# Layers 0 and 2 of a transformer tower: reordered embedding, sparse attention with stationary values, one fused output and quantised-linear stage, and projections of five passes

## The diff under test

- Embedding: the range reduction and the sines are made one batch ahead, the matmuls that add the gathered rows no longer wait for the sines, and the weight reduction on ScalarE comes behind the first sines. The halvings of the first eight tiles are updated on VectorE, with one tile of the eight counted there (three before) and seven on ScalarE.
- Sparse attention: the values are the weights and the probabilities move, 512 columns at a time. GpSimd adds the probabilities of the four key tiles, a matmul with ones sums them over the partitions, ScalarE copies the transposed result out, and TensorE turns it back. Maxima and exponentials take both heads in one instruction. GpSimd alone updates the bounds of all four columns; for the last batch VectorE owns two columns and GpSimd two, each of these in a chain of its own.
- Output projection and quantised linear are one stage; the hidden state between them stays in SBUF, and copies of turned tiles are ScalarE's.
- Dense attention of layer 2: the three products of the split projection over 2 x 96 rows (six passes) become five passes over 128 rows; the tail of 64 rows stands twice, once as high and once as low part.

```diff
...
+    def share(b, i):
+
+        return 1 if i % TB == TB - 1 and (b < B - 2 or i < NQ - LAG) else 2
...
+                def add_up(j, k):
+
+                    pool.wait_ge(s_p, TB * j + k + 1)
+                    if k == 1 and j >= 2:
+                        pool.wait_ge(s_sd, j - 1)
+                    if k > 1:
+                        pool.wait_ge(s_sum, 3 * j + k - 1)
+                    to, pr = total[:, j % 2], prob[:, j % 2]
+                    pool.tensor_tensor(to, pr[:, :, 0, :] if k == 1 else to, pr[:, :, k, :], ALU.add).then_inc(s_sum, 1)
...
                 def halve(b, i):
 
+                    u = b % 2
+                    now, then = (wide, half) if i % 2 == 0 else (half, wide)
+                    left, right = slice(0, share(b, i)), slice(share(b, i), TB)
+                    pool.wait_ge(s_cd, b * SPLITS + i + 1)
+                    c.mark(pool.tensor_scalar(take[:, u, left], cnt[:, u, left], w["K"][:], None, ALU.is_ge))
+                    pool.wait_ge(s_ca, b * SPLITS + i + 1)
+                    c.link(pool.tensor_scalar(take[:, u, right], cnt[:, u, right], w["nK"][:], None, ALU.is_le))
+                    c.link(pool.tensor_tensor(take[:, u], take[:, u], now[:, u], ALU.mult))
+                    c.link(pool.tensor_tensor(lo[:, u], lo[:, u], take[:, u], ALU.add))
                     if i < SPLITS - 1:
+                        c.link(pool.tensor_tensor(mid[:, u], lo[:, u], then[:, u], ALU.add))
                         pool.sem_inc(s_mid, 1)
+                        c.mark(pool.tensor_scalar(now[:, u], then[:, u], 0.5, None, ALU.mult))
...
+                def halve_last(t, i):
+
+                    u = (B - 1) % 2
+                    at = slice(t, t + 1)
+                    counted, moved = ((s_ca2, s_mid2), (s_ca3, s_mid3))[t - 2]
+                    pool.wait_ge(counted, i + 1)
+                    c.link(pool.tensor_scalar(take[:, u, at], cnt[:, u, at], w["nK"][:], wide[:, u, at], ALU.is_le, ALU.mult))
+                    c.link(pool.tensor_scalar(lo[:, u, at], lo[:, u, at], take[:, u, at], None, ALU.add))
+                    if i < SPLITS - 1:
+                        c.link(pool.tensor_scalar(mid[:, u, at], wide[:, u, at], 0.5, lo[:, u, at], ALU.mult, ALU.add))
+                        pool.sem_inc(moved, 1)
...
                 for j in range(NJ):
                     b, n = divmod(j, NPAIR)
                     for g in range(TB):
+                        if g >= 1:
+                            add_up(j, g)
                         at = halving_at(j, g)
                         if at is not None:
                             if at[1] == 0:
                                 begin(at[0])
                             halve(*at)
...
-                def values(j, head, t):
+                def values(j, k):
 
                     b, n = divmod(j, NPAIR)
-                    if t == 0:
-                        pe.wait_ge(s_p, 2 * (TB * j + TB - 1) + head + 1)
+                    pe.wait_ge(s_p, TB * j + k + 1)
+                    if k == 0:
                         wait_v(8 * (b + 1))
                         if j >= 1:
-                            pe.wait_ge(s_o, 2 * (j - 1) + head + 1)
-                    for k in range(TB):
-                        m = pe.matmul(ps_o[:, head, t * V1:(t + 1) * V1], prob[:, j % 2, head, k, t * P:(t + 1) * P],
-                                      v[:, b % 2, k, 2 * n + head, :], start=(k == 0), stop=(k == TB - 1))
-                    if t == TB - 1:
+                            pe.wait_ge(s_ev, j)
+                    for head in range(2):
+                        m = pe.matmul(ps_o[bank(head), 0, :], v[:, b % 2, k, 2 * n + head, :], prob[:, j % 2, head, k, :],
+                                      start=(k == 0), stop=(k == TB - 1))
+                    if k == TB - 1:
                         m.then_inc(s_pv, 1)
 
+                def sums(j):
+
+                    pe.wait_ge(s_sum, 3 * (j + 1))
+                    if j >= 1:
+                        pe.wait_ge(s_o, j)
+                    for t in range(TB):
+                        for head in range(2):
+                            at = (2 * t + head) * DH
+                            n = min(P, S - at)
+                            m = pe.matmul(ps_o[:, 1, at:at + n], total[:, j % 2, head, t * P:(t + 1) * P],
+                                          one[:, 0:n], start=True, stop=True)
+                    m.then_inc(s_sd, 1)
+
+                def turn(j):
+
+                    pe.wait_ge(s_ev, j + 1)
+                    pe.wait_ge(s_rinv, j + 1)
+                    for t in range(TB):
+                        m = pe.transpose(ps_o[:, 1, t * P:(t + 1) * P], outT[:, t * P:(t + 1) * P], ident[:])
+                    m.then_inc(s_tr, 1)
...
                 def exponentials(j, t):
-                    for head in range(2):
-                        act.wait_ge(s_st, 2 * (TB * j + t) + head + 1)
-                        if t == 0 and j >= 2:
-                            act.wait_ge(s_pv, 2 * (j - 2) + head + 1)
-                        act.activation(prob[:, j % 2, head, t, :], ps_s[:, head], ACT.Exp, scale=DH ** -0.5).then_inc(s_p, 1)
+                    act.wait_ge(s_st, 2 * (TB * j + t) + 2)
+                    if t == 0 and j >= 2:
+                        act.wait_ge(s_sd, j - 1)
+                    act.activation(prob[:, j % 2, :, t, :], ps_s[:], ACT.Exp, scale=DH ** -0.5).then_inc(s_p, 1)
+
+                def take_out(j):
+
+                    act.wait_ge(s_pv, j + 1)
+                    if j >= 1:
+                        act.wait_ge(s_tr, j)
+                    act.activation(outT[:], ps_o[:, 0], ACT.Copy).then_inc(s_ev, 1)
...
                 def maximum(j, t):
-                    for head in range(2):
-                        dve.wait_ge(s_mx, 2 * (TB * j + t) + head + 1)
-                        if t == 0 and j >= 2:
-                            dve.wait_ge(s_sh[j % 2], 16 * 8 * (j // 2))
-                        dve.tensor_reduce(nmax[:, j % 2, head, t:t + 1], ps_m[:, head], AX.X, ALU.max,
-                                          negate=True).then_inc(s_nm, 1)
-
-                def normalise(j, head):
+                    dve.wait_ge(s_mx, 2 * (TB * j + t) + 2)
+                    if t == 0 and j >= 2:
+                        dve.wait_ge(s_sh[j % 2], 16 * 8 * (j // 2))
+                    dve.tensor_reduce(nmax[:, j % 2, :, t], ps_m[:], AX.X, ALU.max, negate=True).then_inc(s_nm, 1)
+
+                def invert(j):
+
+                    dve.wait_ge(s_sd, j + 1)
+                    if j >= 1:
+                        dve.wait_ge(s_o, j)
+                    dve.reciprocal(rinv[:], ps_o[:, 1].rearrange("p (n d) -> p n d", d=DH)[:, :, 0]).then_inc(s_rinv, 1)
...
+                def halve_last(i):
+
+                    u = (B - 1) % 2
+                    at = slice(0, 2)
+                    c.mark(count_at(B - 1, 0))
+                    c.link(count_at(B - 1, 1))
+                    c.link(dve.scalar_tensor_tensor(take[:, u, at], cnt[:, u, at], w["K"][:], wide[:, u, at],
                                                     ALU.is_ge, ALU.mult))
...
+    PASSES = ((0, 0), (1, 0), (0, 1), (2, 2), (3, 3))
...
+                    pool.tensor_copy(xs[:, u, 0], xT[:, u, 0]).then_inc(s_xs, 1)
+                    pool.tensor_copy(xs[:, u, 2], xT[:, u, 1]).then_inc(s_xs, 1)
+                    pool.wait_ge(s_xs, 5 * b + 2)
+                    pool.tensor_tensor(xs[:, u, 1], xT[:, u, 0], xs[:, u, 0].bitcast(F32), ALU.subtract).then_inc(s_xs, 1)
+                    pool.wait_ge(s_xs, 5 * b + 3)
+                    pool.tensor_copy(xs[0:TAIL, u, 3], xT[0:TAIL, u, 1]).then_inc(s_xs, 1)
+                    pool.wait_ge(s_xs, 5 * b + 4)
+                    pool.tensor_tensor(xs[TAIL:P, u, 2], xT[TAIL:P, u, 1], xs[TAIL:P, u, 2].bitcast(F32),
...
                 def product(out, cols, u, s_done):
 
 
-                    for k in range(KC):
-                        rows = XROWS[k]
-                        pe.matmul(out, Wh[0:rows, k, cols], xh[0:rows, u, k, :], start=(k == 0), stop=False)
-                        pe.matmul(out, Wh[0:KP, k, cols], xl[0:KP, u, k, :], start=False, stop=False)
-                        m = pe.matmul(out, Wl[0:rows, k, cols], xh[0:rows, u, k, :], start=False, stop=(k == KC - 1))
+                    for n, (i, k) in enumerate(PASSES):
+                        m = pe.matmul(out, Wm[:, k, cols], xs[:, u, i, :], start=(n == 0), stop=(n == len(PASSES) - 1))
                     m.then_inc(s_done, 1)
...
+def output_quant_stage(nc, A, att_d, thr_d, w_d, bias, h_in, h_out):
...
+                def cut(b):
+                    dve.wait_ge(s_x[b], 32)
                     for t in range(TB):
+                        dve.wait_ge(s_abs, 2 * b + t // 2 + 1)
+                        at = a[:, b % NA, t, :]
+                        dve.scalar_tensor_tensor(at, ax[:, b % 2, t, :], thr[:, b % NA, t:t + 1], at,
```

(194 more changed lines are left out.)

712 lines of the change are left out of this document (312 added, 400 removed).

## The program it belongs to

```
# embedding
h = layer_norm(word[ids] + seg + posi + modal + time2vec(age) + time2vec(delay) + npi)

# layer 0 attention: 12 heads of 64, rows sparsified at a quantile, ternary weights
def _sparsify(x, sparsity):
    thr = quantile(abs(x), sparsity, axis=-1)
    return where(abs(x) >= thr, x, 0)
qkv  = _sparsify(layer_norm(layer_norm(h)), s) @ ternary(w_qkv).T
attn = softmax(q @ k.T * 64**-0.5)           # per head
h    = h + _sparsify(attn @ v, s) @ ternary(w_out).T + b_out

# layer 0 feed-forward: quantised linear
x8 = clip(round(layer_norm(h) / 0.02), -128, 127)
h  = h + (x8 @ weight_int8) * 0.02 * 0.01 + bias

# layer 2 attention: 12 heads of 64, dense
qkv = layer_norm(h) @ qkv_w.T + qkv_b
h   = h + softmax(q @ k.T / 8) @ v @ proj_w.T + proj_b
```

## Where the time went without the edit

| | us |
|---|---|
| time before, median of 3 | 4570.19 (4560.44 to 4574.15) |
| profiled execution, time / span | 4546.58 / 4544.8 |
| TensorE busy, share of the span | 3447.9 (76%) |
| VectorE, ScalarE, GpSimd busy | 2600.7, 1774.1, 1614.6 |
| embedding: the eight sine activations begin | 47.5 to 254.3 |
| embedding: last counts of the halvings begin | 425 |
| sparse attention: first and last value product | 501.2, 1412.9 |
| sparse attention: last count begins | 1533.9 |
| output projection: begins, last store issued | 1539.5, 1668.9 |
| quantised linear: first load, last store issued | 1674.0, 1774.6 |
| dense attention: first projection, last output product | 2610.1, 3435.5 |

### One profiled run, no edit

The page is one execution under the profiler, slowest core; times in us unless marked ns, Lnnn a source line. Parts: engine busy times, 40 slices in busy tenths (PEclk is TensorE's granted clock), DMA queues, the critical chain, the costliest instruction groups (busy, mean ns, idle before and its releaser), DMA issues. The chain is left out here.

```text
span 4544.8 us, 59854 instructions
## 1 busy us (share of the span) xinstructions
PE 3447.9 (76%) x19578; PEld 2767.2 (61%) x19578; DVE 2600.7 (57%) x6482; ACT 1774.1 (39%) x3727; POOL 1614.6 (36%) x2676
## 2 busy tenths in 40 slices
PE   3420899999994253996999499999995956796795
PEld 2310687777773252885888355555554856796694
DVE  5677478888895466444343456666663267326221
ACT  3577367777785410221222133333330321332221
POOL 5866112333322102442110235555452234546223
PEclk8665898888895685886999699999996965895897
DMA  4101000000000242001220300000003410761443
GB/s 100 50 22 40 9 19 19 19 16 18 19 15 15 101 146 74 15 15 56 63 63 18 95 4 12 12 12 14 12 8 114 127 46 20 203 198 54 138 138 91
DMA packets 308906, 250.68 MB, mean 55 GB/s; under 512 B 135447, under 2 KB 272427, under 8 KB 308203
## 3 DMA queue, kind: packets, MB, share of 16 engines
q1 hardware_dynamic: 248848, 186.38, 14.9%
q10 hardware_dynamic: 49008, 38.54, 2.8%
q0 software_dynamic: 10752, 22.03, 1.8%
HBM read 168.55 MB, written 77.91 MB: 54 GB/s over the span
## 5 line engine op out<-in xcount | busy, mean ns | idle before, releaser
L743 ACT ACTIVATE l0a_junk<-l0a_ax,l0a_mid 128x768 bf16<-128x768 f32 x480 | 444.1, 926 | 169.9 <-POOLq L44 169.5
L661 PEld LDWEIGHTS l0a_ps_o<-l0a_v,l0a_prob 128*128 128x128 f32 x3072 | 418.3, 214 | 25.4 <-issue 16.7
L661 PE MATMUL l0a_ps_o<-l0a_v,l0a_prob 128*128 128x65 f32 x3072 | 417.1, 295 | 0.0
L1273 ACT ACTIVATE l2a_prob<-l2a_ps_s 128x512 f32<-128x512 f32 x384 | 208.5, 595 | 412.6 <-PE l2a_ps_s L1160 412.6
L1046 POOL TENSOR_TENSOR l2a_total<-l2a_total,l2a_prob 128x512 f32<-128x512 f32 x192 | 240.8, 1278 | 161.2 <-ACT l2a_prob L1273 161.2
L1321 DVE TENSOR_REDUCE l2a_nmax<-l2a_ps_m 128x1 fp32r<-128x512 f32 x384 | 243.5, 676 | 93.7 <-PE l2a_ps_m L1139 92.7
L802 DVE TENSOR_REDUCE l0a_nmax<-l0a_ps_m 128x1 fp32r<-128x512 f32 x384 | 246.6, 684 | 73.9 <-PE l0a_ps_m L629 71.2
L728 ACT ACTIVATE l0a_prob<-l0a_ps_s 128x512 f32<-128x512 f32 x384 | 204.5, 582 | 124.6 <-PE l0a_ps_s L650 124.3
L1046 POOL TENSOR_TENSOR l2a_total<-l2a_prob 128x512 f32<-128x512 f32 x96 | 121.2, 1282 | 246.6 <-ACT l2a_prob L1273 246.6
L1172 PE MATMUL l2a_ps_o<-l2a_prob,l2a_v 128*64 128x512 f32 x768 | 206.5, 617 | 1.3 <-DVE l2a_att L1337 1.0
L839 DVE TENSOR_SCALAR_CACHE_REDUCE l0a_junk<-l0a_ax,l0a_mid 128x768 bf16<-128x768 f32 x192 | 193.3, 1007 | 3.8 <-DVE l0a_smax L825 1.0
(11 more groups left out here) (705 smaller groups left out, 9780.4 us busy)
## 6 DMA issues: line engine op xcount, KB each, us to landing
l0o_a<-d_l0a_att SPq DMA_DIRECT2D x11, 1536.0 KB, 7.7
l3m_w<-in_L_attn_W_dram SPq DMA_DIRECT2D x24, 576.0 KB, 3.9
d_l0a_att<-l0a_o SPq DMA_DIRECT2D x8, 1536.0 KB, 5.7
l3m_w<-in_L_attn_W_dram SPq DMA_DIRECT2D x24, 384.0 KB, 4.1
l3m_w<-in_L_attn_W_dram SPq DMA_DIRECT2D x48, 192.0 KB, 4.7
l4m_w<-in_L_ffn_wo_dram SPq DMA_DIRECT2D x16, 576.0 KB, 3.9
l0a_shift<-l0a_nmax SPq DMA_DIRECT2D x384, 0.5 KB, 2.0
d_l_xs<-l1f_zeros ACTq DMA_DIRECT2D x1, 6144.0 KB, 20.9
```

The lines of the kernel that those rows point to most:

```text
L661: m = pe.matmul(ps_o[:, head, t * V1:(t + 1) * V1], prob[:, j % 2, head, k, t * P:(t + 1) * P], v[:, b % 2, k, 2 * n + head, :], start=(k ...
L743: act.activation(junk[:, t], ax[:, b % 2, t, :], ACT.Sign, bias=mid[:, t:t + 1], scale=-1.0, accum_out=cnt[:, t:t + 1]).then_inc(s_ca, 1)
L1273: act.activation(prob[:, j % 2, head, t, :], ps_s[:, head], ACT.Exp).then_inc(s_p, 1)
```

## Timing with the edit

The edit saved 4.6% of the run time.

| | before | after |
|---|---|---|
| median of 4 runs, us | 4565.31 (4535.68 to 4574.15) | 4342.60 (4322.03 to 4346.40) |
| ratio, with 95% interval | | 0.9543 (0.951 to 0.9576) |
| profiled execution, span | 4544.8 | 4344.6 |

What follows compares the result with a forecast made beforehand. The prediction took four successive stretches, each limited differently, so that gains add: 65 and 25 us in sparse attention, 90 in output and quantised linear, 35 in embedding, 30 in dense attention. Sum -245 gives 4325 us, range 4230 to 4430.

Steps and rivals of the forecast that it cites:

- Fusion: Output projection and quantised linear: fused, 245 us become 155, -90, mostly from second ramp, store and reload, copies moved to ScalarE.
- Sparse attention, pairs: Sparse attention loop: values stationary shorten TensorE's value product, all four engines near 15 us, 17.3 us a pair, about -65.
- GpSimd's additions: Sparse attention: three 1024-element additions a pair, 2 x 1.28 us each, 7.7 us beside some 7 for halvings.
- the forecast's worst case: Sparse attention: additions block the in-order halvings, 22 us a pair (+160); with other losses 4650 us; chance of slower 0.03.
- Thresholds of the last batch: Threshold search behind the sparse attention's last matmul, 121 us: shorter steps, one column's update behind another's count, -25.
- Embedding: Embedding stage: hand-overs bound it; sines a batch ahead, updates on VectorE and a later weight reduction give -35.
- Dense attention: Dense attention, TensorE never idle: one pass fewer in six projections saves 0.7 us a pair, -30 after slower set-up.

## Review

### Why the prediction was right in the sum, and where its steps missed

The forecast was 4325 us (4230 to 4430), the sum of five gains of 65, 25, 90, 35 and 30 us; 4342.6 us was measured. The main cause of the outcome is the fusion of layer 0's output projection with the quantised linear layer: with these two stages put back alone they took 236.8 us instead of 137.7, 99 more, and the kernel 4429 us. Behind it comes the sparse attention: with its old stage put back alone the stage took 72 us more and the kernel 4411 us; between the profiles of the two kernels it is 94. That the sum lies within 18 us is in part luck: the embedding missed its 35 us by 29, layer 1, whose code is the same, took 21 us more, and the 4570 us that the forecast started from is 25 us above what the kernel before took when it was executed again (4545 us, median of 7).

**Fusion: forecast 90 us, measured 99 to 100; its make-up half right.** The forecast gave the fused stage a TensorE load of 14 us and a VectorE load of 13 us a batch and 35 us of fill and drain, and came to 155 us; eight times 14 and 35 are 147. The 245 us that it started from reach 7 us beyond the two stages (237.7), and 137.7 were measured. It laid the gain mostly to the second ramp, the store and reload of the hidden state, and copies moved to ScalarE. The instruction that writes the finished tile (minimum, median and maximum ns, first and last start), before, output stage, then quantised linear stage:

```profile
L1482 DVE TENSOR_TENSOR l0o_o<-l0o_ps_o,l0o_hx x8: 956/957/958, 1573.0 to 1667.7; 128x768 f32<-128x768 f32 x8
```
```profile
L209 DVE TENSOR_TENSOR l0f_o<-l0f_o,l0f_x x8: 957/958/959, 1696.5 to 1773.4; 128x768 f32<-128x768 f32 x8
```

After:

```profile
L1498 DVE TENSOR_TENSOR l0o_o<-l0o_o,l0o_x x8: 957/958/959, 1488.4 to 1572.8; 128x768 f32<-128x768 f32 x8
```

The old stages have a pace of 13.5 and 11.0 us a batch. The eight tiles of the fused one are not evenly spaced: they are written at 1488.4, 1502.3, 1516.2, 1530.0, 1543.9, 1556.9, 1568.1 and 1572.8 us, so its pace is 13.9 us until the loads run out, and the last tiles follow faster because little work is left for them. Eight batches at these paces are 196 us before and 111 after: 85 of the 100 us. What is left over for ramps fell from 42 to 27 us, the other 15. So the ramp, the store and the reload, which the forecast put first, are the small part; the large one is that two passes became one at about the pace of the longer.

The first old stage kept TensorE busy for 75 of 95 us, the second left it idle most of the time, at a granted clock of 0.50, and was VectorE's for 61 of 77 us. The third line is three paces of the fused stage:

```profile
1573.00:1668.00 95.00, 75.39 (x497) 71.36 (x495) 65.27 (x71) 19.35 (x7) 0.00 (x0) 1.00 0.52 174
1697.00:1774.00 77.00, 17.84 (x112) 13.35 (x112) 61.02 (x155) 0.00 (x0) 7.05 (x7) 0.50 0.24 72
```
```profile
1488.40:1530.00 41.60, 36.46 (x264) 34.20 (x264) 35.70 (x72) 20.35 (x21) 5.16 (x3) 1.00 0.52 171
```

A batch of the fused stage is 12.2 us of TensorE and 11.9 us of VectorE, 1 to 2 us under the forecast's loads. Of the three reasons the copies are the one that the rows bear out. VectorE's busy time in the two stages fell from 154 to 96 us, and 37 us of that are copies of turned tiles, which ScalarE makes now. Before (1539 to 1778 us):

```profile
L1474 DVE COPY l0o_aT<-l0o_ps_t 128x768 f32<-128x768 f32 x32 | 30.0, 955 | 36.0 <-PE l0o_ps_t L1501 33.2 <-DVE l0o_hx L1478 2.8
L194 DVE COPY l0f_qT<-l0f_psT 96x512 bf16<-96x512 bf16 x18 | 6.9, 416 | 4.3 <-DVE l0f_o L209 3.4 <-PE l0f_psT L224 0.9
```

With them VectorE would have 133/8 = 16.6 us a batch, an estimate, and would hold the fused stage above 13.9 us; no run left the copies on VectorE.

**Sparse attention, pairs: forecast 65 us, measured 64 from first to last value product between the profiles, and 43 against the old stage in the new kernel (847 and 890 us). The mechanism was only in part the one forecast.** The step said that TensorE's shorter value product (8.7 to some 6.8 us a pair with sums and turns) frees the pair, and GpSimd's new additions take part of that back. Its starting point was misread: the stretch from 760 to 1360 us holds 246 exponentials of the old stage, which is 30.75 pairs of 19.5 us and not 32 of 18.7. The loop took 19.4 us a pair before and 18.0 after, so the difference of 1.4 us came out and both levels lay 0.7 us higher. TensorE's work shrank about as forecast, by 2.2 us a pair where 1.9 was expected.

In the middle of the stage, where halvings run beside each pair, a pair fell from 20.2 us to 18.4 (19.7 with the old stage put back). But with half of the value product taken out of that old stage, a pair there only came to 19.0 us; with VectorE's six counts made half as long, 2.3 us of VectorE a pair, it came to 18.4, just what it is after the change. It is the other way round in the first batch, which has no halvings: there TensorE is busy for 97% of the time, and the batch fell from 93.9 to 76.8 us by the shorter value product and not at all by the shorter counts. Over the whole loop the halved product gave 51 us and the halved counts 40. So TensorE's relief, the forecast's reason, does shorten the stage; in the pairs with halvings relief of VectorE is worth more, and the forecast priced none. It did see all four engines come near 15 us a pair: TensorE, VectorE, ScalarE and GpSimd are at 16.2, 14.3, 14.5 and 13.7. Against the old stage put back, the change took 4 us from the first batch, added 4 to the second, and took 5 to 8 from each later one (116 to 119 us to 111), so its gain lies in the batches with halvings.

VectorE is also what the change relieved most. Before, between 700 and 1220 us (busy us, mean ns):

```profile
L802 DVE TENSOR_REDUCE l0a_nmax<-l0a_ps_m 128x1 fp32r<-128x512 f32 x206 | 132.2, 683 | 18.5 <-PE l0a_ps_m L629 16.9
...
L845 DVE SCALAR_TENSOR_TENSOR l0a_take<-l0a_cnt,l0a_K,l0a_wide 128x1 f32<-128x1 f32 x102 | 22.2, 217 | 1.9
...
L849 DVE SCALAR_TENSOR_TENSOR l0a_mid<-l0a_wide,l0a_lo 128x1 f32<-128x1 f32 x98 | 18.8, 192 | 3.4
...
L847 DVE TENSOR_TENSOR l0a_lo<-l0a_lo,l0a_take 128x1 f32<-128x1 f32 x103 | 16.4, 159 | 3.5
L850 DVE TENSOR_SCALAR l0a_wide<-l0a_wide 128x1 f32<-128x1 f32 x98 | 15.1, 154 | 3.4
```

After, the maxima:

```profile
L761 DVE TENSOR_REDUCE l0a_nmax<-l0a_ps_m 128x2 fp32r<-128x1024 f32 x113 | 138.0, 1221 | 19.4 <-PE l0a_ps_m L534 18.0
```

The last four of before are updates of one bound each, 72.5 us in 25.75 pairs: 2.8 us a pair, all gone to GpSimd. Maxima of two heads in one instruction of 1221 ns instead of two of 683 give 0.6 us more. One count a pair came in; VectorE fell from 437/25.75 = 17.0 to 403/28.25 = 14.3 us a pair. That this relief accounts for the gain in the middle is inferred from counts cut by about as much, which also shorten each step of the halvings; no run has the new stage with only the value product, or only the updates, put back.

**GpSimd's additions: right as a cost, smaller than feared.** The forecast had two times 1.28 us for each; they are 2.37 us for 1024 elements, 7.1 us a pair. The Trainium skill, GPSIMD Engine Reference, section 3.1 "Elementwise — side-by-side cycle accounting", gives about 2.6 cycles an element at 1.2 GHz for a two-input add, which would be 2.2 us here, as an estimate; the trace is 7% above it. With two of the three left out a pair took 17.9 instead of 18.4 us; the 22 us a pair of the forecast's worst case are far off.

**Thresholds of the last batch: forecast 25 us, measured 29** (124 to 95 us between last value product and last threshold; 124 us with the old stage put back too).

**Embedding: forecast 35 us, measured 6: the step that failed.** Hand-overs were held to be the bound, and moving sines and updates to remove them. In part they did: the state of the last batch was stored at 262.6 instead of 277.8 us, 15 us earlier, and batches with halvings came some 28.5 us apart instead of 33.3, while the two intervals ahead of them grew from 23 and 25 us to 26 and 27. But 9 of the 15 us were lost again. The first group's halvings now begin at 131.7 instead of 115.3 us and end behind the loop: from the last store to the first cut of rows it is 23.6 us instead of 14.2. Four rounds of counts begin in it, 4.1 to 4.9 us apart with seven columns on ScalarE, where the old kernel had three. The first cut began at 286.2 instead of 292.0 us, and the later halvings, which are untouched, kept the 6 us. Counting three columns on VectorE instead of one left the batches at 29 us, so ScalarE's counts don't hold the loop. Making the one-hot comparison first left them at 28.7 us; in that run TensorE's additions waited for the gathered rows, which GpSimd issues, instead of for the comparison. So with that hand-over out of the loop the gathers hold it at the same pace; whether the loop would become shorter with both gone is open.

**Dense attention: forecast 30 us net, measured 22.** The pairs gained 33 us, near the estimate of 0.7 us a pair: 826 to 792 us with TensorE still at 98%. TensorE has 160 passes fewer and is busy 34 us less, 0.21 us each, against an estimate of 0.22. The set-up cost 11 us, more than was allowed for. The split of the weights on VectorE after (start, duration):

```profile
2420.43 7.98 DVE L1333 TENSOR_SCALAR l2a_Wm<-l2a_prob 128x768 fp32r<-128x768 f32 x8 [3.98 <-DMA l2a_prob<-in_L_attn_qkv_b_dram]
2428.45 12.56 DVE L1337 SCALAR_TENSOR_TENSOR l2a_Wm<-l2a_prob,l2a_Wm 128x768 fp32r<-128x768 f32 x6
```

20.5 us, against 10.9 us for the same two steps before, and TensorE starts behind it.

**Not foreseen: layer 1.** Its instructions are the same, and in the profiled execution it took 21 us more. Its attention alone, before and after:

```profile
1778.00:2120.00 342.00, 295.32 (x1992) 267.50 (x1992) 157.18 (x370) 82.45 (x160) 126.03 (x115) 0.79 0.08 22
```
```profile
1577.00:1937.00 360.00, 311.48 (x1992) 282.76 (x1992) 158.68 (x370) 82.41 (x160) 125.31 (x115) 0.74 0.07 21
```

1992 matmuls each, at a granted clock of 0.79 and 0.74. Over the ten profiles of this case, one for each kernel, layer 1 took 768 to 794 us: 772 in the changed kernel with two additions left out and in that with the one-hot comparison first, 791 and 792 in those with two output stages or with the old sparse stage. So it doesn't go with the change. What sets it isn't shown.

### What to carry to other kernels

When two stages in a row are held by different engines, add up each engine's work for both at the clock it will have when busy: one pass took about the longer of the two here (13.9 us a batch, from 13.5 and 11.0), which was nearly six times the gain from the ramps (85 and 15 us). Read a pace from tiles in the middle, not from first and last: the average of the seven intervals here is 12.1 us, because the pipeline empties. When a loop has two engines near 90% busy, half a microsecond less on the one that the forecast watches says little; count the small instructions of the other, as four 128x1 updates a step were 2.8 us of a 20 us pair. Which engine holds a loop can change along it, as here from the batch without halvings to those with them; so compare whole loops as well as a stretch. Work moved out of a loop's path is only gained if nothing is left to do behind the loop: look at what the last iteration hands over, not at the period.

### What the runs showed of the hardware

Taking work from TensorE lowered its clock. In the same old stage, between 700 and 1220 us, the granted clock was 0.89 with 90% busy, 0.83 with half of the value product gone and 81% busy, and 0.93 with 92% busy when VectorE was relieved instead. In the dense attention it was 1.00 (2.4 GHz) without idle time, and between 1345 and 1440 us of the kernel after, with 1.2 us of matmuls in 95, it was 0.51, nearly all of it at the lower level of 1.2 GHz. A cut in matmuls that leaves gaps is partly given back: with half of the value product gone, a pair had 3.6 us less of it, but TensorE's busy time fell by 2.4 us only, and matmuls that the edit leaves alone took 455 ns instead of 425. With the value product whole, then halved (busy us, mean ns):

```profile
L515 PE MATMUL l0a_ps_s<-l0a_lq,l0a_hk 64*128 64x512 f32 x210 | 45.4, 425 | 0.0
L515 PE MATMUL l0a_ps_s<-l0a_lq,l0a_hk 64*128 64x512 f32 x218 | 50.3, 455 | 0.0
```

The Trainium skill, TensorE: Matmul & The Clock Gate, section "What's actually happening", has the lower of the two levels for an engine that was idle and the higher for one that was busy; by that rule, these runs agree. After the change the same stretch had 88% busy at a granted clock of 0.95.
